# First stage of a graph network kernel: line of targets read once, table work spread over GpSimd, VectorE and ScalarE

**Profile.** One profiled execution on the slowest core, in us unless ns is written; L12 is line 12 of the kernel. 1 busy time (PEld: TensorE's weight loads), 2 busy tenths in 40 slices (PEclk: granted clock), 3 DMA queues, 4 the chain that ended last, 5 costly groups with the idle time before them and its releaser, 6 DMA issues. The chain is left out here.

```text
span 4716.5 us, 98748 instructions
## 1 busy us (share of the span) xinstructions
PE 3415.2 (72%) x24187; PEld 3054.5 (65%) x24188; DVE 3155.2 (67%) x9084; ACT 1942.5 (41%) x4119; POOL 3271.2 (69%) x3467
## 2 busy tenths in 40 slices
PE   5666666666666666666656888888888888888886
PEld 3455565556556655665654777777777777777776
DVE  6356666666666666666582677777777777777777
ACT  3233333333333333333464444444444444444442
POOL 1377777777777777777255777777777777777772
PEclk8778887887777787778667899999999999999998
DMA  7755555565656565555515555555555555555555
GB/s 216 223 167 168 167 166 168 168 169 167 168 166 169 168 169 167 168 168 168 147 49 122 124 117 121 118 118 121 120 119 120 120 118 118 120 119 119 120 118 141
DMA packets 917420, 681.14 MB, mean 144 GB/s; under 512 B 436669, under 2 KB 764210, under 8 KB 917043
## 3 DMA queue, kind: packets, MB, share of 16 engines
q1 hardware_dynamic: 784235, 349.61, 29.0%
q0 software_dynamic: 133120, 330.78, 27.2%
HBM read 628.06 MB, written 51.80 MB: 144 GB/s over the span
## 5 line engine op out<-in xcount | busy, mean ns | idle before, releaser
L640 POOL DMA_INDIRECT ARENA<-hs_table,ARENA x1664 | 1581.8, 951 | 518.1 <-issue 483.7
L640 POOL DMA_INDIRECT ARENA<-qv_table,ARENA x1664 | 1578.1, 948 | 515.2 <-issue 489.7
L724 PE MATMUL banks<-ARENA 128*128 128x128 f32 x9984 | 1529.6, 311 | 483.7 <-ACT SUM L786 367.8
L724 PEld LDWEIGHTS banks<-ARENA 128*128 128x128 f32 x9984 | 1389.1, 220 | 564.9 <-issue 563.4
L884 DVE TENSOR_TENSOR ARENA<-ARENA,banks 128x512 f32<-128x512 f32 (+1 forms) x832 | 785.0, 944 | 3.1 <-issue 1.0
L853 DVE TENSOR_TENSOR ARENA<-ARENA,banks 128x512 f32<-128x512 f32 x416 | 285.8, 687 | 712.8 <-DMA ARENA<-qv_table,ARENA 597.1
L757 ACT ACTIVATE ARENA<-banks 128x512 f32<-128x512 f32 (+1 forms) x832 | 494.4, 594 | 642.9 <-PE banks L661 550.1
L786 ACT ACTIVATE SUM<-banks,b_v 128x512 f32 x416 | 286.2, 688 | 1030.0 <-DVE ARENA L897 1030.0
L677 PE MATMUL banks<-ARENA 128*128 128x132 f32 x3328 | 644.2, 327 | 0.0
L670 PEld LDWEIGHTS banks<-ARENA 128*128 128x128 f32 x3328 | 577.6, 247 | 56.7 <-issue 23.3
L670 PE MATMUL banks<-ARENA 128*128 128x128 f32 x3328 | 576.1, 331 | 16.9 <-DVE ARENA L853 10.3
(11 more groups left out here) (181 smaller groups left out, 3237.8 us busy)
## 6 DMA issues: line engine op xcount, KB each, us to landing
ARENA<-ks_table SPq DMA_DIRECT2D x1664, 64.0 KB
ARENA<-in_xe_T SPq DMA_DIRECT2D x416, 256.0 KB
ARENA<-qv_table,ARENA POOLq DMA_INDIRECT x1664
ARENA<-flag_table SPq DMA_DIRECT2D x416, 64.0 KB
ARENA<-hs_table,ARENA POOLq DMA_INDIRECT x1664
ARENA<-ed_table SPq DMA_DIRECT2D x1664, 3.0 KB
qv_table<-ARENA SPq DMA_DIRECT2D x50, 256.0 KB, 4.1
ks_table<-ARENA SPq DMA_DIRECT2D x25, 512.0 KB, 4.3
```

The lines of the kernel that those rows point to most:

```text
L640: pool.indirect_dma_start(out=ring[k][:, j * width:j * width + row], out_offset=None, in_=table, in_offset=bass.IndirectOffsetOnAxis(ap=in ...
L724: last = nc.tensor.matmul(at, tile(msg[r % 2], j * S + s), tile(onehot[r % 2], j), start=j == 0, stop=j == GT - 1, skip_group_check=True)
```

**Starting point.**

| | before |
|---|---|
| time, median of 3 | 4719.53 us |
| profiled execution | 4718.33 us |
| its span | 4716.5 us |
| PE / DVE / ACT / POOL busy | 3415.2 / 3155.2 / 1942.5 / 3271.2 us |
| granted TensorE clock, mean | 0.848 |

**Task.**

```python
h = jnp.maximum(_layernorm(x, axis=-1), 0.0)
q, k, v = feat @ Wq + bq, feat @ Wk + bk, feat @ Wv + bv     # feat = h
a = jnp.einsum('ehd,ehd->eh', q[src], k[dst]) / jnp.sqrt(D)
sa = edge_softmax(a, dst)
agg = jax.ops.segment_sum(v[src] * sa[:, :, None], dst)
skip = feat @ Ws + bs
g = sigmoid(concat([skip, agg, skip - agg]) @ Wg + bg)
x = x + prelu(layernorm(g * skip + (1 - g) * agg) * gamma + beta)
```

**Change tried.**

- One line load instead of three; the neighbours across the ends of partitions come as two columns of single elements (`before`, `behind`), and the comparisons of neighbours are made by shifting within the line.
- The loads of x are put around the line's loads. The first index tile of the edge passes is loaded in this stage and kept (`first_index`); both edge passes use it for their first block.
- `m2rel`, `sq`, `hi`, `lo` and the four penalties are made by GpSimd. VectorE keeps the difference, the three comparisons and the four short columns, at ticks 2, 4, 5, 6, 7 and 17.
- The copies of the gate column go from GpSimd to ScalarE.
- The distance stores go from ahead of the first row store to groups 10 to 14, the flag stores from groups 10 to 17 to groups 17 to 24, each behind its group's row stores.

```diff
@@ sync
+                    sp.dma_start(first_index, A["src_tiles"][:, 0:TB]).then_inc(s_w, 16)
...
-                    for k, to in ((1, cur), (0, prev), (2, nxt)):
-                        sp.dma_start(to, line[k:k + EP].rearrange("(p n) -> p n", p=GP)).then_inc(s_line, 16)
-                    for c in range(1, CH):
-                        load(c)
+                    load(1)
+                    load(2)
+                    sp.dma_start(cur, line[1:1 + EP].rearrange("(p n) -> p n", p=GP)).then_inc(s_line, 16)
+                    for k, to in ((0, before), (1 + LINE, behind)):
+                        sp.dma_start(to[0:GP - 1, :], line[k:k + EP - LINE].rearrange("(p n) -> p n", p=GP - 1)[:, 0:1], allow_slow_non_contiguous=True).then_inc(s_line, 16)
+                        k += EP - LINE
+                        sp.dma_start(to[GP - 1:GP, :], line[k:k + 1].rearrange("(p n) -> p n", p=1)).then_inc(s_line, 16)
+                    load(3)
+                    load(4)
...
                     sp.wait_ge(s_same, 1)
                     sp.dma_start(same_table, same_f).then_inc(s_back, 16)
-                    sp.wait_ge(s_const, 3)
-                    sp.wait_ge(s_tables, 1)
-                    for r, t in enumerate((ones, ones, m2rel, hi, lo)):
-                        sp.dma_start(dist_table.rearrange("(p g) r c -> r p g c", p=GP)[r], t.rearrange("p (g c) -> p g c", c=GE)).then_inc(s_stored, 16)
                     sp.wait_ge(s_back, 16)
+                    dists = (ones, ones, m2rel, hi, lo)
...
                         r = q - 2 * CQ
                         if r == 0:
-                            sp.wait_ge(s_tables, 2)
+                            sp.wait_ge(s_const, 3)
+                            sp.wait_ge(s_tables, 1)
+                        if 0 <= r < len(dists):
+                            sp.dma_start(dist_table.rearrange("(p g) r c -> r p g c", p=GP)[r], dists[r].rearrange("p (g c) -> p g c", c=GE)).then_inc(s_stored, 16)
+                        r = q - (Q - len(flags))
+                        if r == 0:
+                            sp.wait_ge(s_ends, 4)
@@ gpsimd
+                    pool.wait_ge(s_rel, 1)
+                    pt(sq, rel, rel, ALU.mult).then_inc(s_rel, 1)
+                    scale_by(m2rel, rel, -2.0, None, ALU.mult).then_inc(s_rel, 1)
+                    pool.wait_ge(s_rel, 2)
+                    copy(hi, sq).then_inc(s_rel, 1)
+                    pool.wait_ge(s_rel, 4)
+                    pt(lo, sq, hi, ALU.subtract).then_inc(s_tables, 1)
...
-                    for q in range(Q):
-                        pool.wait_ge(s_add, (q + 1) * GT)
-                        nc.gpsimd.tensor_copy(z_skip[:, q * GT:(q + 1) * GT], out[q % 2].rearrange("p (t c) -> p t c", c=W)[:, :, W - 1]).then_inc(s_zcol, 1)
+                    for flag, cost in ((head_part, cost_head), (tail_part, cost_tail), (keep_prev, cost_prev), (keep_next, cost_next)):
+                        last = scale_by(cost, flag, 1.0, BIG, ALU.subtract, ALU.mult)
+                    last.then_inc(s_tables, 1)
@@ scalar, behind value_rows(tick - 2)
+                    def skip_column(q):
+                        act.wait_ge(s_add, (q + 1) * GT)
+                        nc.scalar.copy(z_skip[:, q * GT:(q + 1) * GT], out[q % 2].rearrange("p (t c) -> p t c", c=W)[:, :, W - 1]).then_inc(s_zcol, 1)
@@ vector
-                    distances()
                     for q in range(CQ, AHEAD):
                         x_stats(q)
...
                         if tick == 2:
-                            equals()
-                        if tick == CQ + 1:
-                            costs()
+                            distances()
+                        if tick == 4:
+                            heads()
+                        if tick in (5, 6, 7):
+                            equals(tick - 5)
+                        if tick == 3 * CQ + 2:
+                            ends_of_rows()
@@ edge_pass
-                    sp.dma_start(index[0], A["src_tiles"][:, 0:TB]).then_inc(s_index[0], 16)
...
+                            idx = first_index if isinstance(i, int) and b == 0 else index[b]
+                            if s == 0 and idx is not first_index:
+                                block_done(pool, s_index, i, b, 16, 0 if b else 16)
```

More of the change, by code:

```diff
@@ L105, in build @@
         ident = sb("ident", [P, P])
+        first_index = sb("first_index", [P, TB], I32)[:, :]
         z_skip, b_v = sb("z_skip", [P, NT])[:, :], sb("b_v", [P, 1])[:, :]
@@ L197, in prologue @@
             AHEAD = CQ + 2
-            assert Q % CQ == 0 and CH >= 2
+            assert Q % CQ == 0 and CH == 5
             carve = Carve(SUM)
-            prev, cur, nxt = (carve(LINE)[0:GP, :].bitcast(I32) for _ in range(3))
+            cur, (before, behind) = carve(LINE)[0:GP, :].bitcast(I32), (carve(1)[0:GP, :].bitcast(I32) for _ in range(2))
             rel, sq = (carve(LINE)[0:GP, :] for _ in range(2))
@@ L232, in prologue @@
                 sem(f"p_{x}") for x in ("chain", "tables", "stored", "same", "nodes", "back", "keep", "head"))
+            s_rel, s_ends = sem("p_rel"), sem("p_ends")
             s_x = sems("p_x", CH)
@@ L310, in _ @@
                     pool.memset(ones, 1.0).then_inc(s_const, 1)
+                    copy, scale_by = nc.gpsimd.tensor_copy, nc.gpsimd.tensor_scalar
+                    pool.wait_ge(s_rel, 1)
[5 more added lines that the diff above has]
+                    pt(lo, sq, hi, ALU.subtract).then_inc(s_tables, 1)
                     pool.wait_ge(s_head, 1)
-                    pool.wait_ge(s_keep, 3)
+                    pool.wait_ge(s_keep, 5)
                     pt(tiles3(head_part), tiles3(head_part), tiles3(keep_prev)[:, :, 0:1].broadcast_to([GP, TP, P]), ALU.mult).then_inc(s_keep, 1)
                     pt(tiles3(tail_part), tiles3(tail_part), tiles3(keep_next)[:, :, P - 1:P].broadcast_to([GP, TP, P]), ALU.mult).then_inc(s_keep, 1)
-                    pool.wait_ge(s_keep, 5)
+                    pool.wait_ge(s_keep, 7)
                     pool.memset(tiles3(keep_prev)[:, :, 0:1], 0.0).then_inc(s_keep, 1)
                     pool.memset(tiles3(keep_next)[:, :, P - 1:P], 0.0).then_inc(s_keep, 1)
-                    for q in range(Q):
-                        pool.wait_ge(s_add, (q + 1) * GT)
-                        nc.gpsimd.tensor_copy(z_skip[:, q * GT:(q + 1) * GT], out[q % 2].rearrange("p (t c) -> p t c", c=W)[:, :, W - 1]).then_inc(s_zcol, 1)
+                    pool.wait_ge(s_keep, 9)
+                    for flag, cost in ((head_part, cost_head), (tail_part, cost_tail), (keep_prev, cost_prev), (keep_next, cost_next)):
+                        last = scale_by(cost, flag, 1.0, BIG, ALU.subtract, ALU.mult)
+                    last.then_inc(s_tables, 1)
                 @block.scalar
@@ L358, in _ @@
                             value_rows(tick - 2)
+                            skip_column(tick - 2)
                 @block.tensor
@@ L380, in _ @@
                     pe.wait_ge(s_const, 2)
-                    pe.wait_ge(s_w, 11 * 16)
+                    pe.wait_ge(s_w, 12 * 16)
                     nc.tensor.transpose(ps_out[0][:, 0:D], tile(weights, 2), ident[:, :]).then_inc(s_prep, 1)
@@ L419, in gate_column @@
                     def gate_column():
-                        dve.wait_ge(s_w, 11 * 16)
+                        dve.wait_ge(s_w, 12 * 16)
                         v.tensor_tensor(wg[:, 0:1], wg[:, 0:1], wg[:, 1:2], ALU.add).then_inc(s_prep, 1)
@@ L429, in distances, with heads @@
                     def distances():
-                        dve.wait_ge(s_line, 3 * 16)
+                        dve.wait_ge(s_line, 5 * 16)
                         first = tiles3(cur)[:, :, 0:1].broadcast_to([GP, TP, P])
-                        link(v.tensor_tensor(tiles3(rel), tiles3(cur), first, ALU.subtract))
+                        v.tensor_tensor(tiles3(rel), tiles3(cur), first, ALU.subtract).then_inc(s_rel, 1)
+                    def heads():
+                        dve.wait_ge(s_rel, 1)
@@ L433, in distances @@
                         v.tensor_scalar(tiles3(head_part), tiles3(rel), 0.0, None, ALU.is_equal).then_inc(s_head, 1)
[L434 to L448, removed]
+                    def equals(k):
+                        if k == 0:
+                            dve.wait_ge(s_line, 5 * 16)
+                            v.tensor_tensor(keep_prev[:, 1:LINE], cur[:, 0:LINE - 1], cur[:, 1:LINE], ALU.is_equal).then_inc(s_keep, 1)
+                            v.tensor_tensor(keep_prev[:, 0:1], before, cur[:, 0:1], ALU.is_equal).then_inc(s_keep, 1)
+                        if k == 1:
+                            v.tensor_tensor(keep_next[:, 0:LINE - 1], cur[:, 1:LINE], cur[:, 0:LINE - 1], ALU.is_equal).then_inc(s_keep, 1)
+                            v.tensor_tensor(keep_next[:, LINE - 1:LINE], behind, cur[:, LINE - 1:LINE], ALU.is_equal).then_inc(s_keep, 1)
+                        if k == 2:
```

(14 more changed lines are left out.)

**Effect.** About level: a run takes 0.16% less time than it did.

The changed kernel takes 4711.15 us, the median of 20 runs (4707.47 to 4716.34), beside 4718.99 us (4713.92 to 4722.50) for the kernel before. The ratio is 0.9984, 95% interval 0.9978 to 0.9991: 7.8 us less, with an interval from 4 to 10 us. The profiled execution took 4713.71 us, its span is 4711.9 us, and the mean granted clock 0.852. The forecast was 4711.5 us, and a change of under 0.2%, as measured (0.16%), had the largest chance in it. Several terms of its sum were wrong, though, and they cancelled, which was luck.

The account below looks back on a forecast made before the run. In the first stage it took SyncE's late row stores, then TensorE and the DMA engines, as the bound. Stage 5.5 us shorter plus 2.5 us from the kept index: 4719.5 - 8 = 4711.5 us, range 4704 to 4718.

Parts of the forecast that it names:

- a change of under 0.2%: Whole kernel: time within 0.2% of the kernel before, chance 0.56; faster by over 0.2% had 0.38, slower 0.06.
- Who held group 2: First stage: group 2's outputs can't be written until the first row store, issued at 57.55 us, lands; TensorE idles 57 to 67.
- When row stores start: First stage, SyncE queue: row stores start 9 to 11 us earlier, with line loads and distance stores removed ahead of them.
- The other side of my forecast: First stage: small NODE stores still block the queue to about 57 us, and the kernel ends near 4725 us; slower had 0.06.
- The length from there: First stage: 108 us of busy DMA at share 0.86 to 0.90 take 120 to 125 us from a start near 47.
- my 5 to 10 us for the end of the rows: First stage: the rows end at 167 to 172 us instead of 177.
- What is given back: First stage: distances in groups about 6.5 us of DMA work, VectorE's comparisons 1 to 3, trailing flag stores 1 to 2.
- The stage: First stage, 181 us before: 5.5 us shorter in all.
- Removed loads: First stage, ahead of the first store: two of three line loads go, 1.7 MB, some 6 us at 283 GB/s.
- The index tile: Edge passes: the kept index lets GpSimd gather without its wait, 2.5 us in layer 0; nothing that could be priced in layer 1.
- what the comparisons cost: First stage, VectorE: three comparisons of 2.3 us each fall where it is 0.7 to 0.8 busy, costing 1 to 3 us.

**Why the prediction was nearly exact, though several of its steps were not.**

The main cause of the gain is that the outputs of group 2, the third of the 25 and the first that uses an output buffer again, could be written 18.9 us sooner (its additions of the biases begin at 47.47 instead of 66.40 us), of which 5.7 us are left at the end of the first stage; the kept index tile adds the rest. Three things had to go for that, and in the kernel before they ended close together: VectorE's table work ahead of the additions (58.6 us), the landing of the first row stores (65.5 us), and GpSimd's first copy of the gate column (66.3 us). With the distance stores put ahead of the row stores again the changed kernel began group 2 at 71.50 us, its first gather came 18.5 us later, and it took 1.0018 of the time of the one before, some 16 us more than the change.

- **Who held group 2: wrong by a narrow margin.** I wrote that GpSimd does almost nothing, and that until the first row store lands, group 2's outputs can't be written. But GpSimd was busy for 7.64 us of the very ten, 57 to 67 us, in which TensorE idled, and its first copy of the gate column was the last thing waited for. It stood behind 7.3 us of flag products that wait for VectorE's comparisons; two such copies ran from 66.12 to 66.44 us, and the additions began at 66.40, 0.9 us after the store had landed. With the distance stores moved into the groups and nothing else, the stores started 7.9 us sooner, group 2 came only 1.2 us sooner, and the kernel was 7 us slower. With the copies on ScalarE as well, group 2 came at 57.99 instead of 65.21 us, right behind VectorE's comparisons, and the first gather 7.0 us sooner, which is the time of the kernel before (ratio 1.0000). The other 10.5 us, from 57.99 to 47.47, came with the rest of the change, VectorE's table work moved away from there and the stores earlier still; no run takes these two apart. I had priced the stores, had called VectorE's table work mostly hidden (it was, as long as the other two ended later), and had not mentioned the copies.
- **When row stores start: too cautious.** I took 9 to 11 us sooner; it was 15.1 us (57.55 to 42.41). SyncE's queue was through with the loads of x at 31.4 us instead of 39.7, which is 8.3 us where I had 6, although four loads of single elements that I had left out hold it from 20.11 to 27.32 us. From the store of same_table to the first row store it took 1.7 us instead of 8.3: the distance stores are gone, and the store of same_table and its load back took 1.3 us from issue to issue, where I had put 2 to 3 for the wait. The other side of my forecast, the small NODE stores blocking the queue to about 57 us, did not come: they still held it for 9.2 us, but ended at 40.7.
- **The length from there: the work was right, start and share were off, and they cancelled.** For everything from 57 us on, with the distances, I reckoned 108 us of busy DMA engines, at a share of 0.86 to 0.90, from a start near 47 us. From the first row store to the end of the stage, 42.41 to 175.39 us, they were busy for some 109 us at a share of 0.82; the twelve stretches that I had read gave 0.85 in the mean and not 0.86 to 0.90. A start 4.6 us too late made up for a share too high. So my 5 to 10 us for the end of the rows was met (last row store issued at 167.88 instead of 175.93 us, 8.1 us sooner) by luck.
- **What is given back.** I counted 6.5 us for the distances in the groups, 1 to 3 for VectorE and 1 to 2 for flags at the end, 8.5 to 11.5 in all. Of the 18.9 us won at group 2, 13.2 were given back. The trailing flag store is 2.3 us of them: from the last row store's issue to the next phase it is 7.5 instead of 5.2 us, and 5.6 with four of the flags stored in groups 9 to 12, which made the first gather 2.2 us sooner. The distances are the largest part: moved alone in the kernel before, they made the first gather 7.2 us later though group 2 came 1.2 us sooner, some 8.4 us. That leaves about 2.5 us, the comparisons among them, an estimate from these differences that supposes that the distances cost the same in both kernels.
- **The stage: hit.** Forecast 5.5 us shorter, measured 5.73. The 5.5 did not follow strictly from my own terms: rows 5 to 10 us sooner, less 2 to 5 for VectorE and flags, have 4 in the middle.
- **Removed loads: of use to the queue, none as bytes saved.** I set the two line loads at 6 us. Put back in groups 3 and 5, the same 1.7 MB cost nothing (first gather at 175.91 against 176.11 us). So what their removal was worth must lie in the queue, which was through with its loads 8.3 us sooner; no run put them back there, and the changed order of the loads of x is in that number too.
- **The index tile: right in sum, wrong in place.** I gave it 2.5 us in layer 0 and nothing in layer 1. In layer 0 the first gather follows VectorE's first instruction of the phase by 0.72 us instead of 2.47, which is 1.75 us. In layer 1 the way from the last store of its table to the first gather is 11.0 instead of 12.9 us. With the load back in both passes the kernel was at 0.9991 (0.9982 to 1.0001) of the one before, against 0.9984: that time alone can't tell 2.5 from 4 us, but in both layers the first gather waited for the load again. The gathers run at 1.25 us each over both passes (2084 and 2083 us from first to last in layer 0, 2088 and 2090 in layer 1), so a later first gather is a later end in each.
- **VectorE: what the comparisons cost is open, and something was overlooked.** They took the 2.3 us each that I had named, but at 60, 65 and 71 us, where VectorE was 0.99 busy and not 0.7 to 0.8. Whether that cost the stage my 1 to 3 us, no run shows. And GpSimd's work now lies beside the groups, and two tiny instructions of VectorE were stretched by it (below).

The sum of the traced terms is 5.73 + 1.75 + 1.9 = 9.4 us, against 7.8 us measured with an interval of 4 to 10. The profiled pair differs by 4.6 us only, because the stretch between the passes took 281.6 us (last gather of layer 0 to first of layer 1) instead of 279.4, though it holds the 1.9 us won there, and layer 1 took 2089.6 us from first to last gather instead of 2088.0. Such stretches vary from run to run, 277 to 283 us and 2088 to 2093 us over the eight profiles, whose kernels differ there in the index tile alone, so nothing can be said of the change from them.

**What to carry to other kernels.**

When an instruction waits for several things, the profile names one of them; look up everything that it waits for, small copies on a quiet engine too, before pricing the removal of one. Where several waits end close together, as here at 58.6, 65.5 and 66.3 us, taking one away wins only the way to the next. An engine that is busy in the very stretch in which the others idle is a suspect, however quiet it is elsewhere. A small copy that frees a buffer must not stand in program order behind bulk work that waits for someone else. Transfers that can run at any time belong where the DMA engines have room: 1.7 MB more in groups 3 and 5 cost nothing here, while the distance stores, which had run while everything else was held, cost about 8 us in groups 10 to 14. One that trails the last rows cost 2 us, and that much came back when the last four groups stored rows alone.

**What the runs showed of the hardware.**

A VectorE instruction on 128x20 elements, normally 0.18 us, took 1.74 and 3.65 us where GpSimd worked on flags and penalties. From the changed kernel, its group (columns: busy us, mean ns | idle before) and then its two long instances in the timeline:

```profile
L497 DVE SCALAR_TENSOR_TENSOR ARENA<-ARENA 128x20 f32<-128x20 f32 x5 | 5.9, 1186 | 0.2
```

```profile
75.06 1.74 DVE L497 SCALAR_TENSOR_TENSOR ARENA<-ARENA 128x20 f32<-128x20 f32 x1
...
95.93 3.65 DVE L497 SCALAR_TENSOR_TENSOR ARENA<-ARENA 128x20 f32<-128x20 f32 x1
```

The first ended at 76.80 us, where GpSimd's flag product ended at 76.76. The run with the distances in groups and the gate column on ScalarE has the same at 60.16 us: 1.75 us long, ending at 61.91 where the product ended at 61.87. By the Trainium skill, "SBUF — State Buffer", section "Who interferes with whom", a VectorE instruction with two inputs in SBUF contends with a GpSimd instruction that reads SBUF. For VectorE's 2-port modes it adds that whoever issues first has the shared ports for its whole instruction while the other is fully blocked. These two instances agree: both ended with GpSimd's instruction. The second long one agrees with the contention and not with its length: it ended at 99.58 us, 4.5 us into a penalty of 7.09 us that had begun at 95.06. The run with four flag stores earlier repeats that (ended at 99.46, 4.5 us into a penalty that had begun at 94.93). In the changed kernel ScalarE's next step came right behind each of the two, after 3.1 and 3.3 us idle; what that cost the stage, no run shows. The many additions from PSUM (0.56 us each) and the statistics (0.27 us) ran beside GpSimd at their usual length.

Work moved to GpSimd took much longer there. GpSimd had the time (busy for 54 us of the stage's 175), and apart from the instruction above no group of VectorE's instructions was longer than in the kernel before. Per instruction of 104x2048 elements, here in the changed kernel:

```profile
L339 POOL TENSOR_SCALAR ARENA<-ARENA 104x2048 bf16<-104x2048 bf16 x4 | 28.4, 7090 | 0.3
L325 POOL TENSOR_SCALAR ARENA<-SUM 104x2048 bf16<-104x2048 f32 x1 | 5.4, 5387 | 0.0
L324 POOL TENSOR_TENSOR SUM<-SUM 104x2048 f32<-104x2048 f32 x1 | 3.6, 3598 | 37.1 <-DVE SUM L457 37.1
```

VectorE had taken 0.69, 1.22 and 2.29 us for the same three: a factor of 10 for the penalties in bf16, 4.4 for the scaling, 1.6 for the product of two float32 tensors. For a sum of two float32 tensors of 2048 elements the Trainium skill, "GPSIMD Engine Reference", section "3.1 Elementwise — side-by-side cycle accounting", has 4497 ns on GpSimd and 2293 ns on VectorE; here the product took 3598 ns on GpSimd, less than that figure, and VectorE's 2291 ns agree.
